# Ones for the softmax: a small transfer and a strided memset in place of memsets of whole tiles

**Profile.** One profiled execution on the slowest core, in us unless ns is written; L12 is line 12 of the kernel. 1 busy time (PEld: TensorE's weight loads), 2 busy tenths in 40 slices (PEclk: granted clock), 3 DMA queues, 4 the chain that ended last, 5 costly groups with the idle time before them and its releaser, 6 DMA issues.

```text
span 499.3 us, 9567 instructions
## 1 busy us (share of the span) xinstructions
PE 441.8 (88%) x3481; PEld 250.9 (50%) x3481; DVE 402.9 (81%) x836; ACT 257.6 (52%) x550; POOL 116.0 (23%) x151
## 2 busy tenths in 40 slices
PE   8977788889999968879889999999969799989996
PEld 7477767477454413433443435653432433352674
DVE  3796987798989998999999899896887788661363
ACT  2700122214779255137236587557648277749864
POOL 5912112011521143113210113332102002210230
PEclk9997999899999989989989999999999899999999
DMA  5300000186017701000002733005820000000002
GB/s 149 93 2 1 3 0 1 53 187 143 3 52 160 171 0 43 0 2 1 2 0 63 161 80 74 8 2 126 193 64 1 2 1 0 2 2 0 22 2 63
DMA packets 30349, 24.13 MB, mean 48 GB/s; under 512 B 4832, under 2 KB 30048, under 8 KB 30304
## 3 DMA queue, kind: packets, MB, share of 16 engines
q1 hardware_dynamic: 29792, 23.46, 19.6%
q10 hardware_dynamic: 512, 0.07, 0.1%
HBM read 6.67 MB, written 4.19 MB: 22 GB/s over the span
## 4 chain that ended last, share of the span: by engine, by line
PE 44%; DVE 36%; issue 10%; ACT 3%; POOL 3%; DMA 2%; SPq 1%; ACTq 0%; DVEq 0%; POOLq 0%
PE bank L1067 39%; DVE mx L985 8%; DVE my L985 5%; PE bank L1083 4%; DVE xn L820 2%; DVE qa L889 2%; DVE qr L895 2%; DVE bmax L885 1%; DVE xc L858 1%; DVE bst L811 1%; DVE qm L893 1%; DMA Qs<-negm 1%; DVE qr L897 1%; DVE bscale L886 1%; DVE qm L892 1%
## 5 line engine op out<-in xcount | busy, mean ns | idle before, releaser
L727 ACT ACTIVATE probs<-bank 128x512 f32<-128x512 f32 (+1 forms) x304 | 152.7, 599 | 53.6 <-PE bank L1067 52.4
L985 DVE TENSOR_REDUCE mx<-bank 128x1 f32<-128x512 f32 (+3 forms) x216 | 129.7, 660 | 17.3 <-PE bank L1067 16.6
L1067 PE MATMUL bank<-Ks,Qs 120*128 120x512 f16 (+3 forms) x384 | 97.4, 335 | 5.2 <-DVE mx L985 2.3
L1067 PE MATMUL bank<-Qs,Ks 121*128 121x512 f16 (+3 forms) x384 | 87.5, 338 | 6.8 <-DMA Qs<-negm 5.1
L1067 PE MATMUL bank<-probs,vaug 128*32 128x512 f32 (+3 forms) x768 | 81.0, 499 | 4.3 <-POOL probs L599 3.4
L599 POOL TENSOR_SCALAR_AFFINE_SELECT probs<-probs 128x512 f32<-128x512 f32 x64 | 42.7, 670 | 169.5 <-ACT probs L727 169.4
L1067 PEld LDWEIGHTS bank<-Qs,Ks 121*128 121x128 f16 x384 | 31.6, 99 | 73.5 <-ACT probs L727 20.8
L1067 PEld LDWEIGHTS bank<-Ks,Qs 120*128 120x128 f16 x384 | 37.0, 99 | 43.8 <-DVE mx L985 11.8
L1067 PE MATMUL bank<-zerob 128*128 128x128 bf16 x828 | 50.3, 223 | 1.8 <-POOL ident L514 1.8
L985 DVE TENSOR_REDUCE my<-bank 128x1 f32<-128x384 f32 (+3 forms) x88 | 49.7, 631 | 2.3 <-PE bank L1067 2.0
L1067 PEld LDWEIGHTS bank<-zerob 128*128 128x128 bf16 x828 | 49.1, 100 | 4.1 <-POOL ident L514 1.8
(11 more groups left out here) (162 smaller groups left out, 632.5 us busy)
## 6 DMA issues: line engine op xcount, KB each, us to landing
Qs<-rsplit SPq DMA_DIRECT2D x48, 128.0 KB
Ks<-rsplit SPq DMA_DIRECT2D x48, 128.0 KB
split_scratch<-split SPq DMA_DIRECT2D x24, 128.0 KB, 2.4
Qs<-split_scratch SPq DMA_DIRECT2D x16, 96.0 KB
Ks<-split_scratch SPq DMA_DIRECT2D x16, 96.0 KB
out_dram<-x SPq DMA_DIRECT2D x4, 256.0 KB, 2.3
x<-L_attn_x_dram SPq DMA_DIRECT2D x2, 256.0 KB, 3.1
cossin<-rotary_dram SPq DMA_DIRECT2D x1, 512.0 KB, 3.3
```

The source lines that it names most:

```text
L727: nc.scalar.activation(probs[k % 2][:, h0:h0 + nh, 0:w], src, ACT.Exp, scale=SCALE).then_inc(s_exp, 1)
L985: nc.vector.tensor_reduce(dst, src, AX, ALU.max).then_inc(s_mx, 1)
L1067: return nc.tensor.matmul(o, l, r, start=start, stop=stop)
```

**Starting point.**

| what | value |
|---|---|
| median of 3 executions | 500.99 us (499.74 to 502.01) |
| profiled execution: its time, its span | 501.04 us, 499.3 us |
| busy TensorE, VectorE, ScalarE, GpSimd | 441.8, 402.9, 257.6, 116.0 us |
| chain that ended last, by engine | PE 44%, DVE 36%, issue 10%, ACT 3%, POOL 3%, DMA 2% |
| granted TensorE clock, fourth of 40 slices (37.4 to 49.9 us) | 7 tenths |

**Computes.**

```python
# layer 0, recurrence
gate = sigmoid(mean(dt, axis=-1))
h_new = g * h + (1 - g) * xt                      # scan over time
y = y * silu(z) + D_param * xs
x = x + y @ out_proj_w.T
# layer 0, feed-forward: every operand goes through FP4, in blocks of 16
scale = maximum(max(abs(xb)) / 6, 1e-12)
q = GRID[searchsorted(MID, abs(xb / scale))] * sign(xb) * scale
# layer 1, attention
scores = (q @ k + q_rope @ k_rope) / sqrt(40), masked causally
attn = softmax(scores) @ v
```

**Change tried.** The row of ones of each of the four key tiles is now copied by a transfer from one short row of ones (`ones16`, which reuses the first partition of a tile of zeros that nothing reads any more), in place of a memset of 32 partitions of the tile. The ones beside the values are written by a memset of those columns alone, and the 32 spare columns behind each half of a value tile by small memsets, in place of a memset of the whole tile. TensorE waits for the four transfers before its first score product. GpSimd no longer waits for the second normalization before it writes its remaining constants.

```diff
+        ones16 = zerof[0:1, :].bitcast(F16)
...
             sp.wait_ge(s_ones, 1)
+            for g in range(G):
+                sp.dma_start(Ks[g][KR:KR + 1, :, :, :].rearrange("p c h (n q) -> p (c h n) q", q=2 * P),
+                             ones16[:, None, :].broadcast_to((1, 4 * GH, 2 * P))).then_inc(s_row, 16)
...
-                for g in range(G):
-                    link(nc.gpsimd.memset(Ks[g][96:P, :, :, :], 1.0))
+                pool.wait_ge(s_ident, 1)
+                nc.gpsimd.memset(ones16, 1.0)
                 for b in range(B):
-                    ins = nc.gpsimd.memset(vaug[b][:], 1.0)
+                    ins = nc.gpsimd.memset(vaug[b][:, 0:TB * NH * VS].rearrange("p (n c) -> p n c", c=VS)[:, :, HD:VS], 1.0)
+                link(ins)
+                for b in range(B):
+                    for first in (TH * NH * VS, TB * NH * VS):
+                        ins = nc.gpsimd.memset(vaug[b][:, first:first + 32], 1.0)
                 ins.then_inc(s_ones, 1)
...
                 if (stage, b, c) == ("A", 0, 1):
-                    pool.wait_ge(s_norm[0][1], seq("A") + 1)
                     rest_of_constants()
...
+                if (u, n) == (0, 0):
+                    pe.wait_ge(s_row, 16 * G)
                 if n == 0:
                     pe.wait_ge(s_mrow[u % 2], 16 * (u // 2 + 1))
```

More of the change, by code:

```diff
@@ L381, in two_layer_program @@
         s_load = {n: sem("load_" + n) for n in n_load}
-        s_ident, s_ones, s_pad = map(sem, ("ident", "ones", "pad"))
+        s_ident, s_ones, s_row, s_pad = map(sem, ("ident", "ones", "row", "pad"))
         s_stats, s_rstd, s_norm, s_xn, s_xnT, s_xT = (
```

**Outcome.** The edit saved 0.83% of the run time.

| what | before | after |
|---|---|---|
| median | 500.48 us (6 executions, 499.38 to 502.01) | 496.73 us (6 executions, 495.94 to 498.32) |
| ratio, 95% interval | | 0.9917 (0.989 to 0.9944) |
| profiled execution: its time, its span | 501.04 us, 499.3 us | 495.94 us, 494.2 us |
| busy VectorE, GpSimd | 402.9, 116.0 us | 399.6, 99.9 us |

The change makes the kernel faster by 0.83%. The profiled execution after it was the fastest of its six, and the one before was above its median, so the two profiles lie further apart (5.1 us) than the medians (3.75 us).

What follows compares the result with a forecast made beforehand. VectorE's in-order queue was taken to set the pace between 20.7 and 41 us; -3.35 us for two waits plus 0.5 us of delay gave -2.85 us, so 498.2 us, range 496.3 to 500.2.

Steps and rivals of the forecast that it cites:

- The forecast of 3.35 us for the two waits: VectorE before the gate's conversion: scale and exponent product stop waiting for GpSimd's memsets, about 2.5 and 0.85 us back.
- the forecast's 344 ns: Exponent product on VectorE: its length without the wait, about 344 ns, the least of its line elsewhere.
- the value tiles' 2.32 us of memsets: GpSimd: the change takes nearly all of these 2.32 us off it, besides 14.2 us of other memsets.
- ScalarE has the second half of the gate ready just when VectorE would come to it: Gate: ScalarE has its second half ready at 25.26 us, so nearly all of the 3.35 us counts.
- The cost forecast at 0.5 us for the earlier constants: Second normalization, from 7.86 us on: GpSimd's remaining short operations fall on it and delay TensorE by an estimated 0.5 us.
- the forecast's way to no gain: Normalization waits out all remaining GpSimd operations, about 1.5 us; shifted clock steps take the rest, leaving 500.5 us.
- The forecast that the shift reaches the end and that the granted clock stays as it is: Behind the gate, dependences fix the order, so -2.85 us should reach the end; half clock around the mixing product probably stays.

**Why the prediction was right.**

The measured time is 496.73 us, faster than the 500.48 before by a ratio of 0.9917 (0.989 to 0.9944); forecast were 498.2 us, a range of 496.3 to 500.2, and a gain of 2.85 us.

**The main cause.** VectorE's scale of the first weight quantization took 2.69 us and the exponent product 1.20 us because each ended only when a memset of GpSimd ended (23.98 and 26.54 us against 23.93 and 26.31). With the memsets gone they take 0.18 and 0.36 us, and the stretch from the first weight quantization to the start of the mixer's last step shrinks from 17.28 to 13.97 us. That these were waits, and not work or a general slowing, is shown in three ways. With only the value tiles' memset narrowed, the product fell to 0.36 us and the scale stayed at 2.69. With only the key tiles' memsets replaced, both waits went, and the kernel took 497.69 us against 499.55 for the kernel before. With all 14.2 us of key memsets put back, 11.3 of them beside VectorE's two-input products and the scan, nothing was lengthened, and the kernel took 497.83 us against the same 499.55. Held were `tensor_scalar` operations; a reduction (0.55 us) and a reciprocal (0.30 us), which also read one tile, were not lengthened beside the same memsets.

The page "SBUF — State Buffer" of the Trainium skill (Who interferes with whom) says that a VectorE operation in a two-port mode and a GpSimd operation keep each other out for a whole instruction, and that a two-input operation is kept out only by a GpSimd operation that reads. This case's traces agree: the scale came out 0.05 us after the memset ended, and the four two-input steps beside the memsets took 2.36, 4.47, 2.33 and 2.48 us against 2.36, 4.47, 2.33 and 2.47 without them. That the two held operations ran in a two-port mode is not shown; no view names the mode.

**The forecast of 3.35 us for the two waits** was right: 2.51 + 0.84 = 3.35 us by the two operations, and 3.31 by the stretch. Two readings behind it were off without effect: the unheld product takes 0.36 us at its 384 columns (the forecast's 344 ns was that of a narrower tile), and 0.84 us of the value tiles' 2.32 us of memsets are left, where the forecast had nearly all of them gone; they now run before 10 us. That nearly all of the 3.35 us counted was in part luck. The forecast held that ScalarE has the second half of the gate ready just when VectorE would come to it; VectorE now comes too early and waits 0.59 us for it. But the gate's conversion had itself been held before, beside a product of GpSimd that ended at 28.74 us: its two halves took 1.40 us, and take 0.42 and 0.43 now, 0.55 us less. The forecast had neither term; they cancel to 0.04 us, which is the difference between 3.35 and 3.31.

**The cost forecast at 0.5 us for the earlier constants**, which now fall on the second normalization, was 0.33 us by the start of the weight quantization in the profiled execution (21.02 us against 20.69; the three other profiled kernels that keep GpSimd's wait for that normalization start it at 20.68 to 20.86). The normalization takes 1.50 us in place of 1.12, so 0.38 us more and not the 1.5 us of the forecast's way to no gain, and TensorE waits 0.83 us ahead of the transposes. In the two other profiled kernels without GpSimd's wait the cost was about 1.6 us: the granted clock dropped between 12 and 16 us (to between 0.50 and 0.64), and the weight quantization began at 22.25 us, against 20.69, and at 22.34, against 20.77 in the kernel before with the same spare products. The clock dropped there in none of the four kernels with the wait. Whether the earlier constants make it fall more often stays open; three executions against four are too few to tell, and where it fell, TensorE's wait ahead of the transposes was the shorter one (0.43 and 0.30 us).

**The forecast that the shift reaches the end and that the granted clock stays as it is** was half right. At the mixing product the clock is at half in both profiles (0.50 from 40 to 42 us). But the step of 1.61 us between the two profiles, at the first projection of attention, is the clock: it fell to 0.50 there before and did not after. The change does not cause it. With the key tiles' memsets replaced alone, the clock fell there as before, and the lead was 3.03 us behind the projection and 3.11 at the end. With only the value tiles' memset narrowed, or with 24 spare products added to the kernel before and the ones left as they were, the clock held, and the projection took 1.10 us in place of 1.55.

**What is not explained.** The medians differ by 3.75 us, 0.9 more than the forecast gain of 2.85; the interval of the ratio, 2.8 to 5.5 us of 500.48, begins at that gain. Two other kernels without the two long waits gained less in the median, against 499.55 us: 1.86 us with only the key memsets replaced, 1.72 with them put back at a later time. Single executions of one kernel scatter by 2.3 to 4.7 us, and the traces show clock drops that cost 1.2 to 1.6 us each at changing places; in the two first profiles the clock also stayed low for longer before (0.89, 0.50 and 0.76 in the three stretches of 4 us from 392 us) than after (0.72, 0.86, 1.00). So the excess may be clock that falls otherwise in the new schedule, or scatter; these runs do not separate them.

**What to carry to other kernels.**

When a tiny VectorE operation is long in one instance (2.69 us against a median of 0.186), look at what GpSimd ends at that moment: the profile counts the waiting as busy time, and its lists of waits named none for this line. Before taking the memset's work away, see what it lies beside: the end of one key memset held a `tensor_scalar` operation for 2.5 us, while 11.3 us of the same memsets beside two-input products and the scan cost nothing. When a wait goes, look at what the engine meets next: here VectorE then waited 0.59 us for ScalarE, and only another hold that fell away at the same place made up for it. And judge a change of 3 us by its lead over several instructions of the two traces: the step of 1.61 us at a place that the change does not touch was the granted clock there.

**What the runs showed of the hardware that was not expected.**

Which engine waits for the other was not the same from one execution to the next. In the kernel before, a conversion of VectorE (line 892) started 0.94 us behind the two value memsets, which started at 23.99 us; it took 0.36 us, and the two memsets took 2.32. In the kernel before with 24 spare TensorE products added in a later stage, the same conversion started 0.94 us behind them again; it was held to 1.39 us, and the memsets took 2.12. VectorE's line of the first, then the lines of the second:

```profile
24.93 0.36 DVE L892 TENSOR_SCALAR qm<-qa 128x384 int32<-128x384 int32 x1
```

```profile
24.06 2.12 POOL L534 MEMSET vaug<- 128x1184 f32 x2
...
25.00 1.39 DVE L892 TENSOR_SCALAR qm<-qa 128x384 int32<-128x384 int32 x1
```

With VectorE idle beside them, in the kernel with only the key tiles' memsets replaced, the two memsets took 2.10 us. So the 2.32 us can be read as GpSimd's own waiting; that reading rests on one execution of each.

And the granted clock of TensorE fell or held at the first projection of attention, behind the same two waits of 0.99 and 0.72 us, from one execution to another: it fell in two of the five profiled kernels without added products there, and held in three.
